# Attention tiles: TensorE work grouped by width, normalisation ahead of the maximum, and two heads' maximum subtracted by ScalarE

## What was changed

- TensorE's slot n: transposes of tile n, projection of tile n-2, transpose of the result of tile n-1 (these full width), then scores of tile n+2 and weighing of tile n (half width). The projection moves one slot later, into the other PSUM bank; one more slot is run at the end.
- VectorE normalises tile n-1 first in its slot. It subtracts the maximum for heads 0 to 3 and for heads 4 and 5 in two instructions, and negates the maxima of heads 6 and 7.
- ScalarE computes exponentials in four instructions: heads 0 to 3, heads 4 and 5, and heads 6 and 7 one by one out of PSUM with the negated maximum as bias. The transposes of each half wait for their own part.
- Statistics are taken over 384 consecutive pixels of X, two for each row of 6 tiles, 24 in all, where there were 72 of 128 pixels.

```diff
             def exponentials(n):
 
-                act.wait_ge(S["s_sub"], n + 1)
-                nc.scalar.activation(Sx[n % 2], Sx[n % 2], ACT.Exp).then_inc(S["p_ready"], 1)
+                act.wait_ge(S["s_sub"], 2 * n + 1)
+                x = Sx[n % 2]
+                nc.scalar.activation(x[:, 0:4], x[:, 0:4], ACT.Exp).then_inc(S["p_ready"], 1)
+
+                act.wait_ge(S["s_sub"], 2 * n + 2)
+                nc.scalar.activation(x[:, 4:HEADS - AHEADS], x[:, 4:HEADS - AHEADS], ACT.Exp)
+                for k in range(AHEADS):
+                    h = HEADS - AHEADS + k
+                    i = nc.scalar.activation(x[:, h], ps[:, 2 * (n % 2) + 1, 128 * (h - 4):128 * (h - 4) + KEYS],
+                                             ACT.Exp, bias=sneg[n % 2][:, k:k + 1])
+                i.then_inc(S["p_ready"], 1)
...
-                    pe.wait_ge(S["s_sub"], n - 1)
+                    pe.wait_ge(S["p_ready"], 2 * (n - 1))
...
             def attend(n):
 
-                pe.wait_ge(S["p_ready"], n + 1)
                 for j in range(2):
+                    pe.wait_ge(S["p_ready"], 2 * n + j + 1)
...
-                if n >= 2:
-                    pe.wait_ge(S["l0_x"], n - 1)
+                if n >= 3:
+                    pe.wait_ge(S["l0_x"], n - 2)
...
                 if there(n):
                     attend(n)
+                if there(n - 1):
+
+                    pe.wait_ge(S["o_norm"], n)
+                if there(n - 2):
+                    pe.wait_ge(S["ot_ev"], n - 1)
+                    mm(ps[:, 6 + (n - 1) % 2, 128:256], sqT[:, 0, :], OT, start=True, stop=True
+                       ).then_inc(S["pj_ps"], 1)
+                if there(n - 1):
+                    nc.tensor.transpose(ps[:, 6 + (n - 1) % 2, 0:128], On, ident).then_inc(S["ot_ps"], 1)
                 if there(n + 2):
                     scores(n + 2)
-                if there(n - 1):
-
-                    pe.wait_ge(S["o_norm"], n)
-                    nc.tensor.transpose(ps[:, 6 + (n - 1) % 2, 0:128], On, ident).then_inc(S["ot_ps"], 1)
                 if there(n):
                     weigh(n)
-                if there(n - 1):
-                    pe.wait_ge(S["ot_ev"], n)
-                    mm(ps[:, 6 + (n - 1) % 2, 128:256], sqT[:, 0, :], OT, start=True, stop=True
-                       ).then_inc(S["pj_ps"], 1)
...
-                V.tensor_tensor(Sx[par], sc, smax[par].unsqueeze(2).broadcast_to([C, HEADS, KEYS]),
-                                ALU.subtract).then_inc(S["s_sub"], 1)
+                V.tensor_scalar(sneg[par], smax[par][:, HEADS - AHEADS:], -1.0, None, ALU.mult)
+                for hs in (slice(0, 4), slice(4, HEADS - AHEADS)):
+                    k = hs.stop - hs.start
+                    V.tensor_tensor(Sx[par][:, hs], sc[:, hs], smax[par][:, hs].unsqueeze(2).broadcast_to([C, k, KEYS]),
+                                    ALU.subtract).then_inc(S["s_sub"], 1)
...
-            def tile_stats(n):
-                tr, tc = divmod(n, TC)
-                V.bn_stats(stats[:, n, :], Xr[:, 8 * tr:8 * tr + 8, 16 * tc:16 * tc + 16])
+            def half_stats(k):
+                V.bn_stats(stats[:, k, :], X[:, 384 * k:384 * k + 384])
 
             def slot(n):
+                if there(n - 1):
+                    normalise(n - 1)
                 if there(n + 1):
                     masked_less_max(n + 1)
                 if there(n - 2):
                     add_attention(n - 2)
-                if there(n - 1):
-                    normalise(n - 1)
-                if there(n - 3):
-                    tile_stats(n - 3)
+                tr, tc = divmod(n - 3, TC)
+                if tr > 0 and tc in (0, 1):
+                    half_stats(2 * (tr - 1) + tc)
```

More of the change, by code:

```diff
@@ L57 @@
 HALVES = 2 * TC
+AHEADS = 2
 def window(t):
@@ L244, in build_program @@
         srec = carve(HEADS)
+        sneg = [carve(AHEADS) for _ in range(2)]
         assert ao[1] <= 22000
@@ L1222, in _ @@
             pe.wait_ge(S["vt_ev"], 6)
-            for n in range(TILES0 + 1):
+            for n in range(TILES0 + 2):
                 slot(n)
@@ L1536, in add_attention @@
                 v.wait_ge(S["pj_ps"], n + 1)
+                v.wait_ge(S["ot_ev"], min(n + 2, TILES0))
                 xw = Xr[:, 8 * tr:8 * tr + 8, 16 * tc:16 * tc + 16]
-                V.scalar_tensor_tensor(out=xw, in0=ps[:, 6 + n % 2, 128:256].rearrange("p (a b) -> p a b", b=16),
+                V.scalar_tensor_tensor(out=xw, in0=ps[:, 6 + (n + 1) % 2, 128:256].rearrange("p (a b) -> p a b", b=16),
                                        scalar=pjb, in1=xw, op0=ALU.add, op1=ALU.add).then_inc(S["l0_x"], 1)
-            def tile_stats(n):
-                tr, tc = divmod(n, TC)
-                V.bn_stats(stats[:, n, :], Xr[:, 8 * tr:8 * tr + 8, 16 * tc:16 * tc + 16])
+            def half_stats(k):
+                V.bn_stats(stats[:, k, :], X[:, 384 * k:384 * k + 384])
             def slot(n):
+                if there(n - 1):
+                    normalise(n - 1)
                 if there(n + 1):
@@ L1558, in _ @@
             v.drain()
-            tile_stats(TILES0 - 1)
+            for k in range(2):
+                half_stats(2 * (TR - 1) + k)
             def zero_sides():
@@ L1564, in zero_sides @@
                 V.memset(rows[:, :, 4 + W:RP], 0.0)
-            gn_stats(1, TILES0, zero_sides)
+            gn_stats(1, STEPS, zero_sides)
             gn_apply(rows[:, :, 4:4 + W], 0, FIRST_ROWS)
```

## What the kernel has to compute

```python
qkv = depthwise_conv3x3(_gn(x)) + qkv_b            # 8 heads of 16 channels
logits = jnp.einsum('bijnd,bipjqnd->bijnpq', q * 16 ** -0.5, k_win)    # 8x8 window, dilation 2
attn = jax.nn.softmax(logits.reshape(B, H, W, HEADS, KS * KS), axis=-1)
out = jnp.einsum('bijnpq,bipjqnd->bijnd', attn, v_win)
out = jnp.einsum('bchw,oc->bohw', out, proj_w[:, :, 0, 0]) + proj_b[None, :, None, None]
x = x + out
# next layer: _gn(x), mean and variance of 4 channels x 96 x 96 (32 groups)
```

## Baseline

| | us |
|---|---|
| time, median of 3 (lowest, highest) | 1313.87 (1309.11, 1314.81) |
| the profiled execution, its time | 1309.59 |
| its span, slowest core (all cores) | 1307.5 (1292.4 to 1307.5) |
| attention tiles, from first to last weighing | about 133.6 to 394.6 |
| busy from 200 to 250 us (of 50 us): TensorE, VectorE, ScalarE | 47.81, 43.24, 34.61 |
| granted TensorE clock, 250 to 300 us and 300 to 350 us | 0.93, 0.80 |
| VectorE, mean of one: maximum L1514, subtraction L1519, addition L1538, normalisation L1526 and L1528, statistics L1544 | 1.161, 1.167, 0.343, 0.198 and 0.292, 0.284 |
| ScalarE, mean of one: copies L910 (two a tile), copy L915, exponentials L903 | 0.595, 0.278, 1.002 |
| aggregation of 432 statistics columns after the tiles (L1427) | 2.10 |

### Profiler output for the unedited kernel

How to read it: one execution, slowest core, us unless ns; L and a number is a source line. 1 busy time by engine, 2 the same in 40 slices (tenths; PEclk the granted TensorE clock), 3 DMA queues, 4 the chain that set the end, 5 groups by cost and what they waited for, 6 DMA issues and landing times.

```text
span 1307.5 us, 36488 instructions; the slowest of 8 cores (1292.4 to 1307.5 us)
## 1 busy us (share of the span) xinstructions
PE 1144.1 (88%) x16072; PEld 982.4 (75%) x16072; DVE 822.2 (63%) x1355; ACT 432.8 (33%) x837; POOL 458.4 (35%) x420
## 2 busy tenths in 40 slices
PE   0977999999997999999999997599676999999997
PEld 0643888888886888888888885355376999999996
DVE  6825888986992111112333335955558999999996
ACT  1443676765764000001100001000024555555542
POOL 0335474211100600001000001945236777777751
PEclk9985998986997999999999998799897999999998
DMA  9368678887644000000000000000000000000000
GB/s 250 75 163 186 124 146 155 159 145 131 144 83 179 3 3 3 3 3 3 3 3 2 3 3 2 1 1 0 1 1 1 2 1 2 7 1 1 8 1 7
DMA packets 64246, 65.42 MB, mean 50 GB/s; under 512 B 16513, under 2 KB 59985, under 8 KB 63577
## 3 DMA queue, kind: packets, MB, share of 16 engines
q1 hardware_dynamic: 53417, 56.01, 19.3%
q0 software_dynamic: 3536, 4.06, 2.2%
q10 hardware_dynamic: 7136, 3.02, 1.0%
HBM read 56.43 MB, written 10.69 MB: 51 GB/s over the span
## 4 chain that ended last, share of the span: by engine, by line
PE 70%; DVE 9%; DMA 8%; issue 5%; POOL 4%; SPq 2%; DVEq 1%; ACT 1%; POOLq 0%; ACTq 0%
PE ps L1246 25%; PE ps L1364 14%; PE ps L1282 6%; PE ps L1349 6%; PE ps L1184 4%; DVE pad L1573 4%; DMA pad<-values 3%; PE ps L1171 3%; POOL work L666 2%; PE ps L1112 2%; PE ps L1159 2%; DMA qparts<-work 2%; PE ps L1315 2%; PE ps L1213 1%; DMA XG<-in_x 1%
## 5 line engine op out<-in xcount | busy, mean ns | idle before, releaser
L1246 PE MATMUL ps<-pad,w1T 128*64 128x96 f32 x6840 | 327.0, 249 | 34.0 <-DVE pad L1573 33.9
L1246 PEld LDWEIGHTS ps<-pad,w1T 128*64 128x64 f32 x6840 | 291.3, 137 | 68.8 <-DVE pad L1573 67.0
L1364 PE MATMUL ps<-Fwin,pad 128*128 128x176 f32 x1296 | 220.1, 316 | 10.7 <-issue 5.7
L1573 DVE SCALAR_TENSOR_TENSOR pad<-ps,pad 128x96 f32<-128x96 f32 x190 | 48.9, 258 | 285.1 <-PE ps L1246 285.1
L1364 PEld LDWEIGHTS ps<-Fwin,pad 128*128 128x128 f32 x1296 | 196.2, 192 | 12.6 <-issue 7.1
L750 POOL TENSOR_TENSOR pad<-pad 128x768 f32<-128x768 f32 x108 | 160.7, 1489 | 83.9 <-PE ps L1349 64.7
L666 POOL TENSOR_TENSOR work<-pad 128x392 f32<-128x392 f32 (+1 forms) x52 | 72.5, 1423 | 195.3 <-DVE pad L1449 195.3
L1015 ACT ACTIVATE pad<-ps 128x384 f32<-128x384 f32 x216 | 94.3, 488 | 92.8 <-PE ps L1349 92.5
L1349 PE MATMUL ps<-cst,pad 128*128 128x128 f32 x693 | 98.0, 277 | 11.9 <-POOL pad L750 7.4
L782 ACT ACTIVATE tiny<-tiny 128x1 f32<-128x1 f32 x4 | 0.8, 202 | 321.2 <-DVE tiny L1440 321.2
L1514 DVE TENSOR_REDUCE pad<-ps 128x8 f32<-128x968 f32 x72 | 83.6, 1162 | 36.7 <-PE ps L1159 36.3
(11 more groups left out here) (219 smaller groups left out, 1613.4 us busy)
## 6 DMA issues: line engine op xcount, KB each, us to landing
pad<-qparts SPq DMA_DIRECT2D x72, 192.0 KB, 6.4
pad<-values SPq DMA_DIRECT2D x144, 64.3 KB
qparts<-work SPq DMA_DIRECT2D x12, 576.0 KB, 4.3
XG<-in_x SPq DMA_DIRECT2D x4, 1152.0 KB, 12.5
XG<-in_x SPq DMA_DIRECT2D x12, 384.0 KB, 9.4
work<-in_L_conv_feat_s SPq DMA_DIRECT2D x1, 4096.0 KB
work<-kparts SPq DMA_DIRECT2D x36, 96.0 KB, 4.3
pad<-in_qmask POOLq DMA_DIRECT2D x12, 264.0 KB, 5.4
```

The costliest lines, as they stand in the source:

```text
L1246: m = mm(ps[o, bank, 0:W], w1T[:, t, o], rows[:, src, t:t + W], start=False, stop=(t == 8))
L1364: i = mm(ps[:, 3 * (c % 2) + j // 2, 256 * (j % 2):256 * (j % 2) + WINS * CPG], PTS[(2 * c + j // 3) % 4][0:WK, 128 * (j % 3):128 * (j % 3 ...
L1573: V.scalar_tensor_tensor(out=rw, in0=ps[:, bank, 0:W].unsqueeze(1), scalar=0.0, in1=rw, op0=ALU.max, op1=ALU.add).then_inc(S["row_new"], 1)
```

## A guess before measuring

TensorE (3.18 us) and VectorE (3.45 us) together were taken to pace 72 attention tiles; 0.15 us times 72, 11 us, plus 1 us for aggregation, took 1313.9 to 1302 us, range 1291 to 1313 in 8 of 10 cases.

## On the chip

New time over old: 1.0086, so slower.

| | before | after |
|---|---|---|
| time, median (lowest to highest) | 1311.91 (1309.11 to 1314.81), 4 runs | 1323.65 (1319.15 to 1326.44), 4 runs |
| ratio after / before, 95% interval | | 1.0086 (1.0044 to 1.0128) |
| span of the profiled execution, slowest core | 1307.5 | 1317.3 |
| first to last weighing, mean of 8 cores | 261.4 | 275.6 |
| of that at the lower TensorE clock, mean of 8 cores | 28.6 | 57.2 |

Times are us. The rows on the stage are worked out from one profiled execution of each kernel, from the starts of L1184 and L1195, the granted clock in steps of about 2 us, and the starts of L1514 and L1526. All eight cores spent more time at the lower clock than before (41.0 to 75.1 us, where it was 20.5 to 37.5).

A forecast was written before the change was run, and what follows sets the result against it.

The forecast's parts named there:

- The sum for VectorE: Attention tile, VectorE: 3.45 us; subtraction loses 0.25, split and negation cost 0.1, statistics fall to 0.18; about 0.2 us less.
- The way to slower that the forecast named: Attention stage: ScalarE's longer tail and TensorE gaps keep the clock low 35 us more, costing 15 us; slower by over 0.5%: 0.09.
- A change of width: TensorE, attention tile: switching between full-width and half-width work costs about 0.15 us; the new order has two, not four.
- the 0.3 us of the forecast: TensorE, attention tile: two width changes fewer take 0.3 us off 3.18 us, to about 2.9 us.
- The statistics: VectorE: from 284 ns a tile to an estimated 0.18 us; aggregating 144 instead of 432 columns at the end saves 1 us.
- the estimate of 1.5: ScalarE, attention tile: one exponential of 1002 ns becomes four instructions, an estimated 1.5 us; ScalarE comes to about 3.1 us.
- the forecast gain: Whole kernel: 0.15 us times 72 tiles, 11 us, plus 1 us for aggregating statistics; 1313.9 less 12 is 1302 us.
- the 0.2 us and more: Attention tile: about 0.2 us less on VectorE, the limit near 3.1 to 3.2 us; not all tiles were expected to gain it.

## Afterwards

### Why the prediction was wrong

**The outcome and its main cause.** The forecast was 1302 us, 0.9% faster, with 9% for slower; measured was 1323.65 us, 0.9% slower (1.0044 to 1.0128). The main cause is the tensor_scalar by which VectorE negates the maxima of two heads, in an order of work that leaves little room for its delays. Where GpSimd was in one of its tensor_tensor operations of 1.5 to 1.8 us, the negation lasted until that ended: 157 of 158 long ones, 18.5 us a core. Written as a reduction, with everything else of the change in place, it took at most 157 ns and the kernel was level with the one before (1.0002, 0.9971 to 1.0033). Put alone into the kernel before, it cost 0.4% (0.09 to 0.71%).

**The step that failed.** The sum for VectorE charged "some 0.1 us" for the second subtraction and the negation together. The negation alone was 0.42 us in the mean, 0.17 when free and up to 1.82 us. With nothing in the way the sum holds: with the reduction, the negation and both subtractions together took 1.04 us where the one subtraction had taken 1.17. What it left out is the neighbour to wait for: in the kernel before, none of the six VectorE instructions of a tile showed such waits (the longest of each was within 22 ns of its shortest on all cores), and the busy row of GpSimd (35% of the span on the page before) was not read as something that VectorE could meet. The Trainium skill, SBUF — State Buffer, "Who interferes with whom", names tensor_scalar among the operations that can take the port pair that VectorE shares with GpSimd, and says of the pair that "Whoever issues first gets the shared pair for the whole instruction; the other fully blocks"; it says of tensor_reduce on this chip that it never contends. By that rule the negation can wait and the reduction doesn't, and the traces agree, with 1820 ns at most for the one and 157 ns for the other. What lock holds the instruction is not visible in a trace.

**Why 18 us on VectorE cost the kernel.** The negation stands in front of the subtraction, the subtraction in front of the exponentials, and the new order puts the normalisation, which waits for the weighing, in front of all of them. TensorE waited 13.7 us a core for the exponentials, where the kernel before showed none. With the normalisation between the maximum and the subtraction, the same negation, still 15.1 us too long, did much less harm: 2.2 us of such waits and a ratio of 0.9965 (0.9932 to 0.9999). So either remedy alone takes the loss away; both together were not tried.

**The clock.** The way to slower that the forecast named, 35 us more at the lower clock (1.2 GHz, where the full one is 2.4) after ScalarE's tail, for 15 us, is what the trace looks like: 28.6 us more a core, and a stage longer by 14.2 us. A tile at the lower clock took 5.2 us in the median, against 3.5 at the full one. But the clock is a link and not the start: with the reduction in place of the negation the low time was 35.8 us. With a matmul more in each slot the low time was 38.0 us, and the stage was no shorter (274.2 us; ratio 1.0055, 1.0012 to 1.0098). Nor does the sum of TensorE's gaps say how long the clock stays low: with the reduction it idled even more, 30 of 267 us against 28 of 276. What it is about the gaps that lowers the clock stays open.

**What was right.** A change of width costs TensorE about 0.15 us, and the new order saves two of them: a tile in which TensorE never waited took 2.98 us where it had taken 3.26 (medians; the 2.98 with the normalisation between the maximum and the subtraction, which leaves TensorE's order as it is), 0.28 us less for the 0.3 us of the forecast. The Trainium skill, TensorEngine Tiling (Array Packing), "Key Properties", says that changing the tiling mode drains the engine; the traces agree in so far as the same weighing took 1.04 us behind full-width and 0.89 us behind half-width work. The statistics went as forecast: 549 ns for 384 pixels, a third of that a tile, and the aggregation took 0.81 us in place of 2.10. ScalarE's four instructions add to 1.7 us (0.61, 0.40, twice 0.35), near the estimate of 1.5; that ScalarE stood at 2.7 us before is not in its rows, which add to 2.5 (twice 0.595, 0.278 and 1.002).

**Where the forecast gain went.** Even with the reduction, and so without the negation's waits, the kernel only drew level with the one before. The fastest quarter of its tiles lay below 2.93 us, where it was 3.26, so the 0.2 us and more are there when nothing is late. But the mean at the full clock was 3.40 against 3.45: TensorE's waits ahead of scores, weighing and transposes that end on a DMA of queries or values, or on "issue", rose from 11.3 to 18.9 us a core; those on a DMA went from 6.2 to 7.6, those on "issue" from 5.1 to 11.3. The lower clock took 35.8 us a core, 7 us more than in the kernel before. The engines by stretch in the run with the reduction (core 7, 250 to 300 us) have the DMA share at 0.87 at a clock of 1.00, about the 0.86 of the kernel before:

```profile
250.00:300.00 50.00, 45.71 (x853) 40.00 (x852) 44.47 (x109) 42.68 (x108) 10.51 (x8) 1.00 0.87 157
```

And one such wait, in its timeline on core 2, where the queries and then the values were late and the tile ended at the lower clock:

```profile
234.95 0.66 PE L1170 MATMUL ps<-work,pad 118*64 118x121 bf16 x16 [1.77 <-DMA pad<-qparts]
239.00 1.90 PE L1195 MATMUL ps<-pad 121*64 121x17 f32 x32 [3.40 <-DMA pad<-values]
```

Most of the rise is "issue", a wait for which the profile names no releaser. The kept DMA records tell more. The longest such wait is in the middle of a weighing, with one of its 32 records left (core 2, the run with the reduction):

```profile
188.52 0.19 PE L1195 MATMUL ps<-pad 121*64 121x17 f32 x1 [5.57 <-issue]
```

The program waits for nothing at that place. But at 187.16 us, 1.4 us before TensorE went on, a packet of 16 KB of the DMA queue that the profile marks "instruction" (q8) had ended. It is the same everywhere: of the 269 "issue" waits ahead of scores, weighing and transposes in the eight kernels of this case, all 269 ended 1.2 to 2.1 us after such a packet, of which a core gets only 33 or 34 in the whole stage. And they stand at the same places of the program: with the reduction, six of the eight cores stopped after 14 of the 32 records of the tenth tile's weighing. So these waits go with the loading of TensorE's instructions. In the kernel before there were 25 of them, with the reduction 45. Why more of these packets come too late, and whether the load of the DMA engines stands behind it, was not tried and stays open.

### What to carry to other kernels

Before you add even a two-column instruction to VectorE, look whether GpSimd works in that stage, and choose a form that showed no waits beside it: here the tensor_reduce with its negate flag in place of a tensor_scalar from SBUF to SBUF. Read the spread of a small instruction, not its median: 170 ns at the median hid 1749 ns at the top (core 7) and 18.5 us in the sum. And when an order is tightened so that the engines wait for each other in every tile, irregular delays in that ring come through: here 18.5 us of them went with 13.7 us of waits of TensorE, 28.6 us more at its lower clock and 11.7 us more time. Leave slack at the irregular instruction or take it out. Where TensorE stops with no releaser named, compare the end of the stop with the packets of the instruction queue.

### What the runs showed of the hardware that was not expected

- A VectorE tensor_scalar of 2 columns lasted up to 1.83 us. In the five kernels of these runs that have it, 644 such instructions took over 0.3 us, and 642 of them began during a tensor_tensor of GpSimd and ended with it. A tensor_reduce with the same operands took 154 to 157 ns on the slowest core and at most 157 ns in all 576 cases, 192 of which began during such an operation.
- A change between full-width and half-width matmuls cost about 0.15 us each: two of them less made a tile without waits 0.28 us shorter (3.26 to 2.98 us). In single pieces it is 0.15 to 0.20 us (weighing 1.04 to 0.89, single transpose 0.26 to 0.11, projection 0.42 to 0.22 us), of which a part comes back in what then stands behind the weighing.
- All 269 "issue" waits of TensorE in the attention stage of the eight kernels ended 1.2 to 2.1 us after a 16 KB packet of the instruction queue; one lasted 5.57 us, with VectorE and ScalarE idle for most of it.
- TensorE's granted clock was at its lower level for 28.6 us a core in a stage in which the engine idled 13 us of 261, and for 57.2 us where it idled 28 us of 276, but for 35.8 us where it idled 30 us of 267: the sum of the gaps alone doesn't order them.
